# Spline tiles in 512-column steps: clamps and the outer cube on GpSimd, one PSUM operand in each VectorE step, hidden sums copied by VectorE

### What is the reference?

```python
def b_splines(x, grid, k):
    x = x[..., None]
    bases = ((x >= grid[:-1]) & (x < grid[1:])).astype(x.dtype)
    for j in range(1, k + 1):
        left = (x - grid[:-(j + 1)]) / (grid[j:-1] - grid[:-(j + 1)])
        right = (grid[j + 1:] - x) / (grid[j + 1:] - grid[1:-j])
        bases = left * bases[..., :-1] + right * bases[..., 1:]
    return bases

def kan_layer(x, grid, w_base, w_spline):
    base = jax.nn.silu(x) @ w_base.T
    bases = b_splines(x, grid, K)              # 8 cubic splines of every feature
    spline = jnp.einsum('nig,oig->no', bases, w_spline)
    return base + spline
h = kan_layer(xf, grid, w1_base, w1_spline)    # 128 -> 512
out = kan_layer(h, grid, w2_base, w2_spline)   # 512 -> 128
t = t + out
```

### Which lines change?

Each tile is now worked in two halves of four splines. The even splines of a half (j = 0, 1) keep the distance and clamp; their inner cube is built in PSUM bank 5. The odd ones are clamped in x instead (`near`), their distance is taken behind the clamp, and they are built in PSUM banks 7 and 4. All operations but the clamp and the square and cube of the outer part are 512 columns wide. GpSimd runs in the tile loop. VectorE copies the hidden sums that ScalarE copied before. All outputs but the last use PSUM bank 6 in turn (before: 6 and 7 alternating), so output(c) waits until VectorE has added output(c-1) to the result. The loops are written out instead of running as hardware loops. A grid that isn't evenly spaced takes another path, which doesn't run here.

```diff
 # GpSimd, new
+            def job(n, src):
+                for h in range(2):
+                    at = 2 * n + h
+                    pool.wait_ge(s_dist, GB * (at + 1))
...
+                    nc.gpsimd.tensor_scalar(neg[:, h], dist, kn[:, 1:2], kn[:, 1:2], ALU.min, ALU.subtract).then_inc(s_neg, 1)
+                    for j in range(GB):
+                        knot = HALF * h + 2 * j + 3
+                        nc.gpsimd.tensor_scalar(near[:, h, j, :], src, high[:, knot:knot + 1], low[:, knot:knot + 1],
+                                                ALU.min, ALU.max).then_inc(s_near, 1)
+                    pool.wait_ge(s_nsq, at + 1)
+                    nc.gpsimd.tensor_tensor(cube[:, h], cube[:, h], neg[:, h], ALU.mult).then_inc(s_cube, 1)
 # ScalarE
-                nc.scalar.activation(outer[:, g], neg[:, g], ACT.Square).then_inc(s_uv, 1)
-                nc.scalar.activation(inner[:, g], neg[:, g], ACT.Square, bias=knot_bias, scale=2.0).then_inc(s_uv, 1)
+            def outer_square(n, h):
+                act.wait_ge(s_neg, 2 * n + h + 1)
+                nc.scalar.activation(cube[:, h], neg[:, h], ACT.Square).then_inc(s_nsq, 1)
+            def function_pair(n, h, j):
...
+                    act.wait_ge(s_bas, HALF * at + 1)
+                nc.scalar.activation(ps[:, P_BANK, :], neg[:, h, j, :], ACT.Square, bias=kn[:, 1:2], scale=2.0)\
+                    .then_inc(s_psq, 1)
+                knot = HALF * h + 2 * j + 3
+                act.wait_ge(s_near, GB * at + j + 1)
+                nc.scalar.activation(ps[:, S_BANK[j], :], near[:, h, j, :], ACT.Abs, bias=neg_knots[:, knot:knot + 1])\
+                    .then_inc(s_peak, 1)
+                act.wait_ge(s_peak, GB * at + j + 1)
+                nc.scalar.activation(outer[:, h, j, :], ps[:, S_BANK[j], :], ACT.Square, bias=kn[:, 7:8]).then_inc(s_ssq, 1)
+                nc.scalar.activation(inner[:, h, j, :], ps[:, S_BANK[j], :], ACT.Square, bias=kn[:, 7:8], scale=2.0)\
+                    .then_inc(s_ssq, 1)
+            def job(n, src, early=(), mid=(), end=()):
+                for h in range(2):
+                    if h == 1 and not (isinstance(n, int) and n == 0):
+                        silu(n, src)
+                    distances(n, h, src)
...
+                    behind(lambda n, h: function_pair(n, h, 0), n, h)
+                    outer_square(n, h)
+                    behind(lambda n, h: function_pair(n, h, 1), n, h)
 # VectorE
-                nc.vector.tensor_scalar(neg[:, g], da[:, g % 2], kn[:, 1:2], kn[:, 1:2], ALU.min, ALU.subtract).then_inc(s_rp, 1)
-                nc.vector.tensor_tensor(outer[:, g], outer[:, g], neg[:, g], ALU.mult).then_inc(s_d5, 1)
...
+                        dve.wait_ge(s_psq, GB * at + j + 1)
+                        nc.vector.scalar_tensor_tensor(ps[:, P_BANK, :], neg[:, h, j, :], kn[:, 0:1], ps[:, P_BANK, :],
+                                                       ALU.add, ALU.mult).then_inc(s_inner, 1)
+                        if j == 0:
+                            dve.wait_ge(s_cube, at + 1)
+                        dve.wait_ge(s_inner, GB * at + j + 1)
+                        o = slot(n, HALF * h + 2 * j + 1)
+                        nc.vector.scalar_tensor_tensor(o, ps[:, P_BANK, :], 0.0, cube[:, h, j, :], ALU.min, ALU.subtract)\
+                            .then_inc(s_bas, 1)
+                        a = ps[:, S_BANK[j], :]
+                        dve.wait_ge(s_ssq, 2 * (GB * at + j + 1))
+                        nc.vector.scalar_tensor_tensor(outer[:, h, j, :], a, kn[:, 1:2], outer[:, h, j, :],
+                                                       ALU.subtract, ALU.mult).then_inc(s_prod, 1)
+                        nc.vector.scalar_tensor_tensor(a, a, kn[:, 0:1], inner[:, h, j, :], ALU.subtract, ALU.mult)\
+                            .then_inc(s_prod, 1)
+                        dve.wait_ge(s_prod, 2 * (GB * at + j + 1))
+                        o = slot(n, HALF * h + 2 * j + 2)
+                        nc.vector.scalar_tensor_tensor(o, a, 0.0, outer[:, h, j, :], ALU.min, ALU.subtract)\
+                            .then_inc(s_bas, 1)
...
+            def h_out(c):
+                dve.wait_ge(s_used, (hidden_tile(c) + 1) * (NG + 1))
...
+                for m in range(MT):
+                    nc.vector.tensor_copy(h_sb[:, m, :], ps[:, m, :]).then_inc(s_h3, 1)
...
+                job(0)
+                job(1, mid=(inverses, lambda: copy(0)))
+                job(output_tile(0), mid=(lambda: copy(1), lambda: ln_scale(dve, 1, 2)))
+                job(output_tile(0) + 1, mid=(lambda: copy(2), lambda: ln_scale(dve, 1, 3)))
+                job(output_tile(0) + 2, mid=(lambda: copy(3),))
+                job(output_tile(0) + 3)
+                for c in range(2, NC):
+                    job(hidden_tile(c), mid=(lambda: h_out(c - 1),))
+                    late_h_jobs(c - 1)
+                late_h_jobs(NC - 1)
+                add_out(NC - 1)
```

More of the change, by code:

```diff
@@ L32 @@
 NG = NBAS // GB
+HALF = NBAS // 2
 FF = 512
@@ L101, in build @@
         neg_knots = sb("neg_knots", [P, NKNOT])
+        low = sb("low", [P, NKNOT])
+        high = sb("high", [P, NKNOT])
         kn = sb("kn", [P, 8])
@@ L173, in build @@
         h_sb = take(MT, CH)
-        neg = take(NG, GB, CH)
-        outer = take(NG, GB, CH)
-        inner = take(NG, GB, CH)
+        spline_space = used[0]
+        used[0] += 2 * CH
+        dist = take(GB, CH)
+        neg = take(2, GB, CH)
+        cube = take(2, GB, CH)
+        near = take(2, GB, CH)
+        outer = take(2, GB, CH)
+        inner = take(2, GB, CH)
+        late_xc = take(2, CH)
+        late_sq = take(2, CH)
+        assert used[0] <= late_end
         feats = x[:, 0:CH]
-        used[0] -= 3 * NG * GB * CH
+        late_used, used[0] = used[0], spline_space
         base = take(2, NKNOT, CH)
+        used[0] = late_used
         side = take(2, CH)
@@ L229, in out_bank, with behind, later @@
         def out_bank(c):
-            return ps[:, bass.ds(6 + c % 2, 1), :].rearrange("p o n -> p (o n)")
+            return ps[:, 0 if isinstance(c, int) and c == NC - 1 else 6, :]
+        P_BANK, S_BANK = 5, (7, 4)
         def hidden_features(m):
             return h_sb[:, bass.ds(m, 1), :].rearrange("p o n -> p (o n)")
-        def behind(what, n, g, lag):
-            if g >= lag:
-                what(n, g - lag)
+        def behind(what, n, h):
+            if h == 1:
+                what(n, 0)
             elif not isinstance(n, int) or n > 0:
-                what(n - 1, g + NG - lag)
+                what(n - 1, 1)
+        def later(n, h):
+            return not isinstance(n, int) or n > 0 or h > 0
         def chunk(t, c):
@@ L268, in batch_rows, with centred, squared @@
             return acc[:, t, b * IROWS:b * IROWS + IMG, :].rearrange("p r w -> p (r w)")
+        def centred(j, c):
+            return late_xc[:, c - 2, :] if j == 1 and c >= 2 else chunk(xc, c)
+        def squared(j, c):
+            return late_sq[:, c - 2, :] if j == 1 and c >= 2 else chunk(sq, c)
         def devs(c, n=1):
@@ L280, in ln_centre @@
             eng.wait_ge(s_ln[j]["mean_ps"], c + 1)
-            nc.vector.tensor_tensor(chunk(xc, c), chunk(src, c), ps[:, LN_BANKS[j][c][0], :], ALU.subtract)\
+            nc.vector.tensor_tensor(centred(j, c), chunk(src, c), ps[:, LN_BANKS[j][c][0], :], ALU.subtract)\
                 .then_inc(s_ln[j]["centred"], 1)
@@ L285, in ln_square @@
             eng.wait_ge(s_ln[j]["centred"], c + 1)
-            nc.scalar.activation(chunk(sq, c), chunk(xc, c), ACT.Square).then_inc(s_ln[j]["squared"], 1)
+            nc.scalar.activation(squared(j, c), centred(j, c), ACT.Square).then_inc(s_ln[j]["squared"], 1)
         def ln_var(eng, j, c):
@@ L309, in ln_diag @@
             eng.wait_ge(s_ln[j]["inv"], c + 1)
-            nc.gpsimd.tensor_tensor(chunk(sq, c).rearrange("p (b n) -> p b n", n=P),
+            nc.gpsimd.tensor_tensor(squared(j, c).rearrange("p (b n) -> p b n", n=P),
                                     ident.unsqueeze(1).to_broadcast([P, CH // P, P]),
@@ L316, in ln_bcast @@
             eng.wait_ge(s_ln[j]["diag"], c + 1)
-            nc.tensor.matmul(ps[:, LN_BANKS[j][c][3], :], ones[:, :], chunk(sq, c), start=True, stop=True)\
+            nc.tensor.matmul(ps[:, LN_BANKS[j][c][3], :], ones[:, :], squared(j, c), start=True, stop=True)\
                 .then_inc(s_ln[j]["bcast_ps"], 1)
@@ L321, in ln_scale @@
             eng.wait_ge(s_ln[j]["bcast_ps"], c + 1)
-            nc.vector.tensor_tensor(chunk(xn, c), chunk(xc, c), ps[:, LN_BANKS[j][c][3], :], ALU.mult)\
+            nc.vector.tensor_tensor(chunk(xn, c), centred(j, c), ps[:, LN_BANKS[j][c][3], :], ALU.mult)\
                 .then_inc(s_ln[j]["done"], 1)
@@ L385, in _, with last_diags @@
             ln_diag(pool, 1, 1)
-            for c in range(2, NC):
-                ln_diag(pool, 1, c)
+            def job(n, src):
+                for h in range(2):
```

(200 more changed lines are left out.)

95 lines of the change are left out of this document (27 added, 68 removed).

### Where does the old version spend its time?

One profiled execution on the slowest core, in us unless ns is written; L12 is line 12 of the kernel. 1 busy time (PEld: TensorE's weight loads), 2 busy tenths in 40 slices (PEclk: granted clock), 3 DMA queues, 4 the chain that ended last, 5 costly groups with the idle time before them and its releaser, 6 DMA issues.

```text
span 495.9 us, 4020 instructions
## 1 busy us (share of the span) xinstructions
PE 406.0 (82%) x1036; PEld 188.7 (38%) x1036; DVE 435.3 (88%) x548; ACT 374.1 (75%) x535; POOL 36.1 (7%) x46
## 2 busy tenths in 40 slices
PE   3999978497995699799999999955999945565574
PEld 2334544365581444344444444421444411221221
DVE  4999979653336899999999999999999999999996
ACT  1572355436357989998899989988998899989980
POOL 9100013022311200000000000000000000000000
PEclk9999999799788599999999999998899999988979
DMA  8500000000000000000000000000000000000000
GB/s 314 227 0 2 0 0 0 2 0 1 0 0 1 1 0 1 0 0 1 0 1 0 0 1 0 0 0 21 0 0 0 0 0 22 1 0 21 0 1 22
DMA packets 3200, 7.93 MB, mean 16 GB/s; under 512 B 368, under 2 KB 2672, under 8 KB 2928
## 3 DMA queue, kind: packets, MB, share of 16 engines
q1 hardware_dynamic: 2608, 7.08, 3.7%
q10 hardware_dynamic: 576, 0.66, 0.5%
HBM read 6.69 MB, written 1.05 MB: 16 GB/s over the span
## 4 chain that ended last, share of the span: by engine, by line
PE 47%; DVE 36%; ACT 7%; issue 6%; DVEq 2%; DMA 1%; SPq 0%; ACTq 0%
PE ps L957 13%; PE ps L985 12%; DVE arena L1268 10%; DVE arena L1266 10%; DVE arena L1283 6%; PE ps L754 5%; PE ps L736 3%; DVE arena L1285 3%; PE ps L865 2%; PE ps L884 2%; ACT x L613 2%; DVE arena L1260 2%; PE ps L765 2%; DMA x<-in_x 1%; PE ps L317 1%
## 5 line engine op out<-in xcount | busy, mean ns | idle before, releaser
L985 PE MATMUL ps<-arena,w 128*128 128x512 f32 (+1 forms) x288 | 138.3, 628 | 46.9 <-DVE arena L1283 35.3
L985 PEld LDWEIGHTS ps<-arena,w 128*128 128x128 f32 x288 | 54.4, 197 | 130.3 <-issue 91.3
L1268 DVE SCALAR_TENSOR_TENSOR arena<-arena,kn 128x1024 f32<-128x1024 f32 x80 | 103.2, 1290 | 0.0
L586 ACT ACTIVATE arena<-arena 128x1024 f32<-128x1024 f32 x80 | 83.9, 1049 | 25.4 <-DVE arena L1260 23.5
L957 PE MATMUL ps<-arena,w 128*128 (+1 forms) x216 | 96.8, 610 | 5.7 <-ACT arena L656 3.2
L1266 DVE TENSOR_TENSOR arena<-arena 128x1024 f32<-128x1024 f32 x80 | 97.6, 1220 | 0.0
L587 ACT ACTIVATE arena<-arena,kn 128x1024 f32<-128x1024 f32 x80 | 90.7, 1133 | 0.0
L613 ACT ACTIVATE x<-arena,neg_knots 128x512 f32 (+1 forms) x128 | 84.4, 707 | 0.0
L1283 DVE SCALAR_TENSOR_TENSOR arena<-arena 128x1024 f32 (+1 forms) x60 | 73.3, 1222 | 3.2 <-DVE arena L1268 2.9
L957 PEld LDWEIGHTS ps<-arena,w 128*128 128x128 f32 x216 | 42.0, 195 | 60.2 <-issue 56.2
L1260 DVE TENSOR_SCALAR arena<-x,kn 128x1024 f32<-128x1024 f32 x60 | 48.6, 809 | 2.2 <-ACT x L613 2.2
(11 more groups left out here) (169 smaller groups left out, 367.2 us busy)
## 6 DMA issues: line engine op xcount, KB each, us to landing
w<-in_w SPq DMA_DIRECT2D x2, 2304.0 KB, 13.4
x<-in_x SPq DMA_DIRECT2D x4, 256.0 KB, 5.5
out<-t SPq DMA_DIRECT2D x4, 256.0 KB, 2.2
arena<-in_wa ACTq DMA_DIRECT2D x1, 288.0 KB, 5.4
arena<-in_wb SPq DMA_DIRECT2D x1, 256.0 KB, 6.3
consts<-in_consts ACTq DMA_DIRECT2D x1, 192.0 KB, 4.0
arena<-in_consts ACTq DMA_DIRECT2D x1, 136.0 KB, 6.6
vecs<-in_vecs ACTq DMA_DIRECT2D x1, 28.0 KB, 5.7
```

What stands on the lines that cost most here:

```text
L586: nc.scalar.activation(outer[:, g], neg[:, g], ACT.Square).then_inc(s_uv, 1)
L985: ins = nc.tensor.matmul(out_bank(c), w2[:, m, k, :], operand(n0 + m, k), start=(m == 0 and k == 0), stop=(m == MT - 1 and k == SLOTS - 1))
L1268: nc.vector.scalar_tensor_tensor(inner[:, g], neg[:, g], kn[:, 0:1], inner[:, g], ALU.add if g < NG - 1 else ALU.subtract, ALU.mult)\
```

### How long did it take before?

| | before |
|---|---|
| median of 3 runs | 498.01 us |
| profiled execution, its own time | 497.68 us |
| its span | 495.9 us |
| VectorE busy | 435.3 us (88%) |
| TensorE busy (matmul) | 406.0 us (82%) |
| ScalarE busy | 374.1 us (75%) |
| GpSimd busy | 36.1 us (7%) |
| mean granted TensorE clock | 0.941 of full speed |

### Faster or slower?

The edit cost 12.5% of the run time.

| | before | changed |
|---|---|---|
| median | 497.52 us (4 runs) | 559.79 us (558.88 to 560.48, 4 runs) |
| ratio to before | | 1.1251, interval 1.1226 to 1.1276 |
| span of the profiled execution | 495.9 us | 557.6 us |
| VectorE busy | 435.3 us | 403.6 us |
| ScalarE busy | 374.1 us | 373.1 us |

The account below looks back on a forecast made before the run. The prediction took the spline tiles to bound the kernel, through VectorE with ScalarE nearly as full. It summed 498 - 8 + 10 + 6 + 6 - 2 = 510 us, said 505 for overlap, and gave 488 to 522 (8 times in 10).

Parts of the forecast that it names:

- the tile of 15.4 us: Steady spline stretch: one tile was put at 15.4 us, with VectorE and ScalarE both nearly full and linked by single PSUM banks.
- 8 us gained: Spline tiles: 20 tiles, each 0.4 us shorter, were to take 8 us off the kernel.
- GpSimd needs about 1.1 to 1.27 us for 512 columns: GpSimd's new work in the spline tiles: 1.1 to 1.27 us per 512 columns, 13 to 15 us a tile.
- the 13 to 15 us that I gave: GpSimd's total work in one spline tile, put at 13 to 15 us, just beside the tile's 15.4 us.
- the 15.2 I wrote: ScalarE's work in one spline tile: 25 units of 512 columns at 0.62 us, put at about 15.2 us.
- where I had counted 15.8: Spline tile of the kernel before: VectorE's 38 operations in 40 us, 15 to a tile, gave about 15.8 us.
- No collision of VectorE and GpSimd: Spline tiles: GpSimd's slowdown beside VectorE steps with two SBUF operands (1.93 and 2.06 us) should go with the PSUM operand.
- The copies and borders, 10 + 6 us: Hidden sums: 16 copies on VectorE cost 10 us; about 2 us of empty VectorE at three chunk borders costs 6 us.
- The late last copy of the first chunk, 6 us: Last first-layer copy, mid fifth tile: hidden(1) starts late, the sixth tile needs its ring slots and loses perhaps 6 us.
- The way to the other side: Faster case: waits hide behind each other, a tile takes 14.5 us, gaining 26 us against 20, near 490 us; faster 0.33.

### Why was the prediction wrong?

The prediction was slower, 505 us, with a range of 488 to 522 us. Measured were 559.79 us. The direction was right, but the tile of 15.4 us, which the sum rests on, took 17.86 us: instead of 8 us gained, the tiles lost about 30.

**The main cause.** GpSimd's clamp of 128x1024 float32, minimum and then subtraction, takes 3.78 us. ScalarE's square of its result can't start earlier, and ScalarE has other work for only part of that time: it stands for 1.42 us in nearly every one of the 40 half tiles (57.2 us in all), and VectorE behind it. A tile so takes 17.86 us. With the subtraction alone replaced by a maximum (the splines are then not computed rightly) the clamp takes 1.19 us, ScalarE is busy 39.64 of 40 us, a tile takes 14.80 us and the kernel 501.54 us: 58.3 of the 62.3 us are gone.

**The step that failed: "GpSimd needs about 1.1 to 1.27 us for 512 columns".** That was read from products of two inputs, and carried to a clamp with a subtraction in it, which VectorE had done in 0.81 us. It would have made the clamp of 1024 columns 2.2 to 2.5 us. The product was sized well: 2.36 us for 1024. The clamp of x by minimum and maximum was cheaper, 0.76 us for 512. The clamp with the subtraction was 3.78 us. For the sum over a tile this matters less than it seems: two clamps, four short ones and two products make 2 x 3.78 + 4 x 0.76 + 2 x 2.36 = 15.3 us, just above the 13 to 15 us that I gave, and alone it would still have allowed a tile of 15.4 us. But I compared this sum with the tile, as if GpSimd only had to keep up. What counts is one clamp's own duration between two dependent steps of ScalarE. From the start of the clamp to the end of ScalarE's other work there are 2.4 us (339.26 to 341.64 us). A clamp of the forecast size would about have fitted; the 1.4 us by which this one is longer stand out.

The Trainium skill ("GPSIMD Engine Reference", Engine selection) says that one-input elementwise work is roughly line-rate on GpSimd and two-input work about twice as slow as on VectorE. The product agrees: 2.36 us on GpSimd for 1024 columns, 1.22 us on VectorE before. The clamp by minimum and maximum is near it: 1.19 us, beside 0.81 us for VectorE's own clamp before. The one with a subtraction or an addition isn't: 3.78 and 3.70 us, slower than the two-input product. Here the measurement decides.

**A tile at 15.4 us, set by VectorE and ScalarE.** It was 17.86 us in the changed kernel, for the reason above. With the short clamp it is 14.80 us, and there ScalarE sets it, as its 25 operations of 512 columns at 0.6 us suggest (at the 0.62 us that I took they make 15.5 us, and not the 15.2 I wrote). Before, a tile took 16.4 us on average by the starts of its instructions, where I had counted 15.8 out of one stretch of 40 us. So with the short clamp the tiles would have gained about 30 us where I put 8. That the 501.54 us of that run lie near my 505 is therefore partly luck. The steps of VectorE with a PSUM operand took 0.69 and 0.75 us each.

**No collision of VectorE and GpSimd,** because each VectorE step now has an operand in PSUM. Held as far as the trace tells: the product of 1024 columns takes 2.36 us beside a working VectorE, just under two of the 1.27 us that 512 columns took, and all 40 clamps lie between 3770 and 3779 ns. In the kernel before, a GpSimd product under VectorE steps with two SBUF inputs took 1.93 us; the same product beside a VectorE step with one input in PSUM took 1.04 us, here in the timeline of the kernel before:

```profile
149.86 1.04 POOL L310 TENSOR_TENSOR arena<-consts,dev 128x512 f32<-128x512 f32 x1
...
150.13 0.69 DVE L322 TENSOR_TENSOR xn<-arena,ps 128x512 f32<-128x512 f32 x1 [1.35 <-PE ps L317]
```

The Trainium skill ("GPSIMD Engine Reference", Key points) names two kinds of VectorE instructions that contend with GpSimd, those in a 2-port performance mode and those with two SBUF inputs. The trace agrees with it on the second; no run here was made to show the first.

**The copies and borders, 10 + 6 us.** The sum was right, its parts weren't. With the 16 copies put back on ScalarE and all else kept, the kernel took 543.99 us, 15.8 us less than the changed one. But I had put 10 us as work on a full VectorE, and VectorE was busy only 32 of 40 us. What the copies cost is waiting on ScalarE, because they stand behind the half tile that VectorE still has to finish: at a border ScalarE waits 4.60 us. By the starts of the clamps, the copies on VectorE cost 2.6 us at each of three borders and 2.3 us in each of three tiles of the first chunk. That 16 and 15.8 agree is luck.

**The late last copy of the first chunk, 6 us.** A little low. It held TensorE for 29.9 us, and the half tile that had to wait for ring slots behind it took 7.8 us more (16.95 instead of 9.19); with the short clamp it took 11.0 us more (18.66 instead of 7.66). With the copies back on ScalarE at the same places of the order, that half was still late (16.8 us), so the 15.8 us don't contain it. No run moved that copy earlier.

**The way to the other side,** a tile at 14.5 us and 490 us in all, asked for a clamp that this pair of operations doesn't give. With the short clamp and the copies on ScalarE the kernel took 485.48 us, 2.4% less than before, but its splines are not computed rightly. The clamp (58.3 us) and the place of the copies (15.8 us) together account for 74 us; the other parts of the change gave back 12 on balance.

### What carries over to other kernels?

Before work is moved to an idle engine, cost the very operation there, with its pair of functions and its shape; two pairs of functions in the same instruction on the same data differed by a factor of three here. And don't only ask whether the engine's sum fits beside the others: for each piece that another engine waits for, set its duration against the work that the waiting engine has in between. Copies that free a buffer did better here on the engine that needed the result than behind the work of the engine that lagged.

### What was unexpected of the hardware?

On 128x1024 float32 in SBUF, GpSimd's two-function operation with scalars took 1.19 us for minimum and maximum, 3.70 us for addition and minimum, and 3.78 us for minimum and subtraction; the two-input product took 2.36 us. The durations of the slow pair hardly vary (3770 to 3779 ns over 40 instances), whatever the other engines do. Why an addition beside a minimum costs so much, and whether it would be cheap as an instruction of its own, no run here shows.
